# An adaLN block on eight cores: keys scaled after the transpose, second layer norm's first half moved forward, weights rounded by GpSimd DMAs

## Chip, cores and metric

One Trainium2 chip, all 8 cores, one launch. The metric is the device time in microseconds of the slowest core. Each core runs the same program on its own 512 tokens; nothing is exchanged between cores.

## What is computed

A transformer block with adaptive layer norm, batch 4, 1024 tokens of width 128, 512 keys, and a mixture of 8 experts (hidden width 512, top 2, exact GELU). Cut to what matters:

```
mod = silu(c) @ wmod                    # six vectors of 128 per batch: sa, ca, ga, sb, cb, gb
ga, gb = sign * max(|.|, 0.25)
h  = layernorm(x) * (1 + ca) + sa
s  = (h @ k.T) * scale[key]             # scale = every 256th row of h, one number per key
x  = x + ga * (softmax(s) @ v)
h  = layernorm(x) * (1 + cb) + sb
w  = softmax over the two largest of (h @ Wr + br)
x  = x + gb * sum_e w[e] * (gelu(h @ W1[e] + b1[e]) @ W2[e] + b2[e])
```

## The kernel before

The tokens of a core are 4 tiles of 128 (TT = 4), in two halves of two tiles. Every engine has its instruction order written out by hand, with semaphores between engines. "hi" and "lo" are a float32 value split into its rounding to fp32r and the rest; an expert matmul is three passes: lo weights by hi input, hi by hi, hi by lo.

- **Loads.** The SP queue issues `first`, `wm_first`, `k`, `late` (modulation weights, v, biases, router) and then the eight experts' weights `wraw` (L211, 512 KB each). `x` goes on ScalarE's queue.
- **Modulation and keys.** TensorE starts with filler matmuls (`fill`, L260: FILL_START = 6 before the first modulation product, FILL_KEYS = 4 before the first transposes), computes the first modulation columns (L274) and transposes the normalized scaling rows (L277) from which VectorE makes `kfac`, one factor per key (L596). ScalarE multiplies the keys by it (`ks`, L454, four tiles), TensorE transposes them, VectorE copies them to `kT` (L602).
- **Attention.** Normalized input is transposed in two halves (`turn_input`), ScalarE applies the modulation (`ht`, L459). `scores(t)` (L301) waits for both halves; `maxima(t)` on VectorE (L613); `exps(t)` (L464) and `probs_T(t)` (L469) on ScalarE; `turn_probs(t)` and `sums(t)` (L319) on TensorE. `ga` is built in five VectorE steps between the maxima and multiplied into v (`vg`, L633), for which `sums(0)` waits.
- **Second layer norm.** Per tile `residual` (L661), `statistics2`, `aggregate2`, per half `variances2`, `root(1, h)` on GpSimd (L238), `normalize2` (L680), `turn_input2(h)` on TensorE, `input2_T(h)` on ScalarE (`h2hi`, L486), `full_input` (L688) and `split_input` (`h2lo`, L694) on VectorE.
- **Experts.** `up` (L361, L362, L365) then 40 GELUs (L495), the split of the hidden units (L502 or L723, L730), `down` (L397 to L399), gate and sum on VectorE (L736, L742). Experts 0 and 1 are taken in halves of the tokens: `up_first` is expert 0, half 0; then `up(1, 0)`, `up(0, 1)`, `up(1, 1)`. Before `turn_input2(0)` TensorE has four more filler matmuls (FILL_NORM).
- **Rounding of the weights.** `hi_w` on VectorE for experts 0 and 1 (L619), on ScalarE for experts 2 to 7 (L448: 2 and 3 after attention, ahead of the GELU table load; 4 to 7 between the GELUs). `lo` halves are made on GpSimd for experts 0 and 1 (`split_w`, L248, four in a row and then `root(1, 0)`, `root(1, 1)`) and on VectorE for the others (`low_w`, L747).

ScalarE's order at the start of the experts, before the change:

```python
input2_T(0)
act.wait_ge(s["x2T_ps"], 2)
act.activation(x2T[:, :], ps_x2T[:, :], ACT.Copy).then_inc(s["acc_ready"], 1)
act.wait_ge(late_in, 16)
input2_T(1)
gelu(0, 0, 0)
```

Of the kernel before, what the change touches and what calls it, by code (L numbers as in the profile page):

```python
# [6 lines left out]
ALU = mybir.AluOpType  # L7
# [10 lines left out]
FILL_START, FILL_KEYS, FILL_NORM = 6, 4, 4  # L18


def adaln_block(nc, first, x, wm_first, k, late, w, gates, out):
# [34 lines left out]
    with ExitStack() as ctx:  # L56
# [30 lines left out]
        ks = sb("ks", [P, KC, D])  # L87
# [52 lines left out]
        ps_ht = (ps[3], ps[6])  # L140
# [11 lines left out]
        ps_fill, ps_fill2 = ps[5], ps[7]  # L152

        first_in, x_in, wm_first_in, k_in, late_in = map(sem, ("first_in", "x_in", "wm_first_in", "k_in", "late_in"))
        w_in = [sem(f"w_in{e}") for e in range(E)]
# [46 lines left out]
        with nc.Block() as block:  # L202
# [21 lines left out]
            def _(pool):  # L224
# [18 lines left out]

                def split_w(e, part):
# [5 lines left out]
                for e in range(2):  # L250
                    split_w(e, 0)
                    split_w(e, 1)
                root(1, 0)
                root(1, 1)

            @block.tensor
            def _(pe):
# [27 lines left out]
                turn_input(1)  # L285
                pe.wait_ge(s["ks_ready"], 1)
                turn(ps_k, ks[:, :, :]).then_inc(s["ks_ps"], 1)
                pe.wait_ge(late_in, 16)
                pe.matmul(ps_ga[:, 0:D], sil[:, 3:4].to_broadcast([P, P]), WM_GA, start=True, stop=True).then_inc(s["ga_ps"], 1)
                pe.wait_ge(s["ht_ready"], 1)  # L290
                for mo, wm in ((SB, WM_SB), (CB, WM_CB), (GB, WM_GB)):
                    mm = pe.matmul(ps_mod2[:, mo:mo + 1], wm, sil[:, 3:4], start=True, stop=True)
                mm.then_inc(s["mod2_ps"], 1)
# [9 lines left out]
                def turn_probs(t):  # L303
# [578 lines left out]
```

## Time and profile before

| | us |
|---|---|
| median of 2 runs (81.0 to 82.11) | 81.55 |
| the profiled execution's own time | 80.33 |
| its span, slowest core (core 1) | 78.8 |
| spans of the eight cores | 77.9 to 78.8 |
| outside the span | 1.5 |

The span runs from the first to the last instruction of a core; the execution's time adds what lies around it. The profiled execution was 1.2 us quicker than the median of the runs. In the profile a busy TensorE (PE) includes pipelined passes whose ends are modelled, so starts are the safer numbers; PEclk is the granted clock, 1.00 being 2.4 GHz.

### The profile page before, as it was taken

The page shows a single profiled execution, that of the slowest core. Times are in us where ns is not written, and L with a number is a line of the kernel's source. Part 1 is how long each engine was busy: PE and PEld are TensorE (multiplying, and loading weights), DVE is VectorE, ACT ScalarE, POOL GpSimd, SP SyncE. Part 2 cuts the span into 40 slices and gives each one's busy share as a digit, 9 for nine tenths or more (in the row PEclk, how much of TensorE's full clock was granted, in tenths as well). Part 3 has the DMA queues.
Part 4 walks back from the last instruction along what each step waited for, and adds up shares of the span by engine and source line. Part 5 has one row for each costly group of instructions (what it writes and reads, how often), then busy time and mean ns, then how long its engine had stood idle before and what let it go on. Part 6 is the DMA issues. An engine that isn't in the chain of part 4 may idle for free.

```text
span 78.8 us, 1487 instructions; the slowest of 8 cores (77.9 to 78.8 us)
## 1 busy us (share of the span) xinstructions
PE 66.0 (84%) x377; PEld 54.9 (70%) x377; DVE 60.5 (77%) x131; ACT 53.8 (68%) x90; POOL 9.1 (12%) x16
## 2 busy tenths in 40 slices
PE   0977599659993989999999999999999999989400
PEld 0955363329992979998998888787878787859300
DVE  0089366999875669989999567879689999879880
ACT  2510820794699299999599999999999999970000
POOL 3027003266633000000000000000000000000000
PEclk9999999999999999999999999999999999999995
DMA  0796999999810000000000689992000000000003
GB/s 0 215 154 186 278 349 304 327 302 324 308 44 0 0 4 0 0 0 0 8 9 3 75 145 288 227 252 87 0 0 0 4 0 0 0 0 0 0 0 133
DMA packets 3335, 7.93 MB, mean 101 GB/s; under 512 B 376, under 2 KB 888, under 8 KB 3328
## 3 DMA queue, kind: packets, MB, share of 16 engines
q1 hardware_dynamic: 3184, 7.58, 34.5%
q10 hardware_dynamic: 144, 0.26, 0.9%
q8 instruction: 3, 0.05, 0.3%
q14 instruction: 4, 0.03, 0.2%
HBM read 7.57 MB, written 0.28 MB: 100 GB/s over the span
## 4 chain that ended last, share of the span: by engine, by line
PE 64%; DMA 10%; issue 7%; DVE 7%; ACT 4%; SPq 2%; DVEq 1%; ACTq 0%
PE ps L361 10%; DMA late_sb<-late 10%; PE ps L365 10%; PE ps L362 9%; PE ps L397 7%; PE ps L399 7%; PE ps L398 7%; PE ps L319 5%; PE ps L301 2%; ACT gel L495 2%; PE ps L264 2%; DVE vg L633 2%; DVE acc L742 2%; ACT sphi L502 1%; PE ps L260 1%
## 5 line engine op out<-in xcount | busy, mean ns | idle before, releaser
L730 DVE TENSOR_TENSOR splo<-gel,sphi 128x1024 fp32r<-128x1024 f32 x16 | 19.6, 1223 | 5.0 <-ACT sphi L502 4.6
L495 ACT ACTIVATE gel<-ps,late_sb 128x512 f32<-128x512 f32 (+1 forms) x40 | 21.0, 606 | 0.2 <-PE ps L365 0.2
L361 PE MATMUL ps<-h2hi,wlo 128*128 128x512 f32 (+1 forms) x40 | 14.1, 356 | 1.6 <-ACT h2hi L486 1.3
L397 PE MATMUL ps<-sphi,wlo 128*128 128x256 f32 (+1 forms) x44 | 14.9, 339 | 0.3 <-issue 0.3
L399 PE MATMUL ps<-sphi,whi 128*128 128x256 f32 (+1 forms) x44 | 14.7, 333 | 0.0
L398 PE MATMUL ps<-splo,whi 128*128 128x256 f32 (+1 forms) x44 | 14.6, 332 | 0.0
L502 ACT ACTIVATE sphi<-gel 128x1024 fp32r<-128x1024 f32 x12 | 12.7, 1061 | 2.5 <-PE ps L399 0.8
L362 PE MATMUL ps<-h2hi,whi 128*128 128x512 f32 (+1 forms) x40 | 13.8, 349 | 0.0
L365 PE MATMUL ps<-h2lo,whi 128*128 128x512 f32 (+1 forms) x40 | 13.6, 352 | 0.0
L397 PEld LDWEIGHTS ps<-sphi,wlo 128*128 128x128 f32 x44 | 8.3, 188 | 1.9 <-issue 1.0
L361 PEld LDWEIGHTS ps<-h2hi,wlo 128*128 128x128 f32 x40 | 7.5, 188 | 2.9 <-issue 1.9
L398 PEld LDWEIGHTS ps<-splo,whi 128*128 128x128 f32 x44 | 8.3, 189 | 0.9
L399 PEld LDWEIGHTS ps<-sphi,whi 128*128 128x128 f32 x44 | 8.3, 188 | 0.9
L362 PEld LDWEIGHTS ps<-h2hi,whi 128*128 128x128 f32 x40 | 7.5, 189 | 1.0
L747 DVE TENSOR_TENSOR wlo<-wraw,whi 128x512 fp32r<-128x512 f32 x12 | 8.2, 681 | 0.0
L365 PEld LDWEIGHTS ps<-h2lo,whi 128*128 128x128 f32 x40 | 7.3, 188 | 1.1
L260 PE MATMUL ps<-ident 128*128 128x128 f32 x28 | 5.1, 346 | 1.9 <-POOL ident L228 1.9
L464 ACT ACTIVATE gel<-ps,nmax 128x512 f32<-128x512 f32 x4 | 2.8, 688 | 5.3 <-DVE nmax L613 5.3
L438 ACT ACT_TABLE_LOAD x4 | 5.1, 1283 | 1.6 <-POOL ident L226 1.6
L448 ACT ACTIVATE whi<-wraw 128x1024 fp32r<-128x1024 f32 x6 | 6.2, 1045 | 0.0
L248 POOL TENSOR_TENSOR wlo<-wraw,whi 128x512 fp32r<-128x512 f32 x4 | 5.1, 1268 | 8.3 <-DVE whi L619 8.3
L260 PEld LDWEIGHTS ps<-ident 128*128 128x128 f32 x28 | 4.6, 250 | 1.9 <-issue 1.9
(96 smaller groups left out, 81.3 us busy)
## 6 DMA issues: line engine op xcount, KB each, us to landing
wraw<-w SPq DMA_DIRECT2D x8, 512.0 KB, 12.1
gbc<-gates SPq DMA_DIRECT2D x8, 256.0 KB, 8.3
late_sb<-late SPq DMA_DIRECT2D x1, 540.0 KB, 7.8
x_sb<-x ACTq DMA_DIRECT2D x1, 256.0 KB, 3.3
k_sb<-k SPq DMA_DIRECT2D x1, 256.0 KB, 6.0
out<-outT SPq DMA_DIRECT2D x2, 128.0 KB, 1.9
wm_first_sb<-wm_first SPq DMA_DIRECT2D x1, 128.0 KB, 3.2
first_sb<-first SPq DMA_DIRECT2D x1, 64.5 KB, 3.1
```

The costliest lines, as they stand in the source:

```text
L260: pe.matmul(to[:, 0:P], ident[:, :], ident[:, :], start=True, stop=True)
L361: pe.matmul(ps_u[j][:, c], wlo[:, e, tile(j)], h2hi[:, c], start=True, stop=False)
L362: pe.matmul(ps_u[j][:, c], whi[:, e, tile(j)], h2hi[:, c], start=False, stop=False)
L365: pe.matmul(ps_u[j][:, c], whi[:, e, tile(j)], h2lo[:, c], start=False, stop=True).then_inc(s["u_ready"], 1)
L397: pe.matmul(to[:, c], lo, sphi[:, e % 2, j, c], start=(j == 0), stop=False)
L398: pe.matmul(to[:, c], hi, splo[:, e % 2, j, c], start=False, stop=False)
L399: mm = pe.matmul(to[:, c], hi, sphi[:, e % 2, j, c], start=False, stop=(j == HC - 1))
L448: act.activation(whi[:, e, :], wraw[:, e, :], ACT.Copy).then_inc(s["w_hi_act"], 1)
L495: act.activation(gel[:, e % 2, j, c], ps_u[j][:, c], ACT.Gelu, bias=b1c[:, n:n + 1]).then_inc(s["gel_ready"], 1)
L502: act.activation(split_part(sphi, e, part), split_part(gel, e, part), ACT.Copy).then_inc(s["sp_hi_act"], 1)
L730: dve.tensor_tensor(split_part(splo, e, part), split_part(gel, e, part), split_part(sphi, e, part).bitcast(F32), ALU.subtract).then_inc(s[ ...
L747: dve.tensor_tensor(wlo[:, e, c], wraw[:, e, c], whi[:, e, c].bitcast(F32), ALU.subtract).then_inc(s["w_lo_dve"], 1)
```

## The change

1. **Keys.** The raw keys are transposed as soon as they land; ScalarE copies the result (`kraw`). TensorE also turns each column of `kfac`, broadcast to 128 columns, into `ps_kcols`, and VectorE multiplies the two to `kT`. The four scalings on ScalarE and VectorE's copy go.
2. **First score.** `scores(t)` waits only for the half of `ht` that it reads; `turn_input(1)` and the `ga` product come after `scores(0)`, the second modulation product after `scores(1)`. On VectorE `kT` comes between `normalize(0)` and `normalize(1)`.
3. **ga** reads PSUM directly, in four steps instead of five, three of them ahead of `maxima(0)`. The signs of `gb` are worked out later, between the experts' splits.
4. **hi_w on VectorE** for experts 0 and 1 moves back by up to two maxima.
5. **Attention's end.** `sums(1)` comes before `turn_probs(2)`; VectorE does the statistics of tile 0 before `residual(1)`.
6. **Second layer norm.** `turn_input2(0)` comes ahead of `turn_residual(0)`, without fillers. `turn_input2(1)` moves from inside `up_first` to the middle of `up(1, 0)`. On ScalarE `input2_T(1)` comes after six GELUs instead of ahead of all. `full_input(1)` and `split_input(1)` follow `low_w(2, 0)`.
7. **Rounding of experts 2 to 7** leaves ScalarE: GpSimd issues a DMA for each from `w[e]` in HBM into the fp32r tile, 512 KB each, six in all.
8. FILL_START is 11 instead of 6.

```diff
-FILL_START, FILL_KEYS, FILL_NORM = 6, 4, 4
+FILL_START, FILL_KEYS = 11, 4
...
+                def round_by_dma(e):
+                    pool.dma_start(whi[:, e, :], w[e]).then_inc(whi_in[e], 16)
...
-                for e in range(2):
-                    split_w(e, 0)
-                    split_w(e, 1)
+                round_by_dma(2)
+                round_by_dma(3)
+                split_w(0, 0)
+                split_w(0, 1)
+                split_w(1, 0)
                 root(1, 0)
+                round_by_dma(4)
+                split_w(1, 1)
                 root(1, 1)
+                for e in range(5, E):
+                    round_by_dma(e)
...
+                pe.wait_ge(k_in, 16)
+                turn(ps_k, k_sb[:, :, :]).then_inc(s["kraw_ps"], 1)
                 fill(FILL_KEYS, ps_fill)
+                pe.wait_ge(s["kfac_ready"], 1)
+                for j in range(KC):
+                    mm = pe.transpose(ps_kcols[:, tile(j)], kfac[:, j:j + 1].to_broadcast([P, P]), ident[:, :])
+                mm.then_inc(s["kcols_ps"], 1)
...
                 scores(0)
+                turn_input(1)
+                pe.wait_ge(late_in, 16)
+                pe.matmul(ps_ga[:, 0:D], sil[:, 3:4].to_broadcast([P, P]), WM_GA, start=True, stop=True).then_inc(s["ga_ps"], 1)
                 scores(1)
+                for mo, wm in ((SB, WM_SB), (CB, WM_CB), (GB, WM_GB)):
+                    mm = pe.matmul(ps_mod2[:, mo:mo + 1], wm, sil[:, 3:4], start=True, stop=True)
+                mm.then_inc(s["mod2_ps"], 1)
                 scores(2)
                 turn_probs(0)
                 scores(3)
                 turn_probs(1)
                 sums(0)
+                sums(1)
                 turn_probs(2)
-                sums(1)
                 turn_probs(3)
...
+                turn_input2(0)
                 turn_residual(0)
-                fill(FILL_NORM, ps_fill2)
-                turn_input2(0)
                 turn_residual(1)
                 up_first()
+                up(1, 0, range(0, HB))
+                turn_input2(1)
+                up(1, 0, range(HB, HC))
                 logits(0)
-                up(1, 0)
                 up(0, 1)
...
+                act.wait_ge(s["kraw_ps"], 1)
+                act.activation(kraw[:, :], ps_k[:, :], ACT.Copy).then_inc(s["kraw_ready"], 1)
...
-                hi_w(2)
-                hi_w(3)
                 table(ACT.Gelu, 1)
...
                 input2_T(0)
+                act.wait_ge(late_in, 16)
+                for j in range(HC):
+                    gelu(0, j, 0)
+                gelu(1, 0, 0)
+                gelu(1, 1, 0)
+                input2_T(1)
+                gelu(1, 2, 0)
+                gelu(1, 3, 0)
                 act.wait_ge(s["x2T_ps"], 2)
                 act.activation(x2T[:, :], ps_x2T[:, :], ACT.Copy).then_inc(s["acc_ready"], 1)
...
                 normalize(0)
+                dve.wait_ge(s["kraw_ready"], 1)
+                dve.wait_ge(s["kcols_ps"], 1)
+                dve.tensor_tensor(kT[:, :], kraw[:, :], ps_kcols[:, :], ALU.mult).then_inc(s["kT_ready"], 1)
                 normalize(1)
```

VectorE's order from here to the experts, in words: the `ga` steps 1 to 3, `maxima(0)`, `ga` step 4, `maxima(1)`, three small copies of the second modulation, `hi_w(0, 0)`, `maxima(2)`, `vg`, `maxima(3)`, `hi_w(0, 1)`, `hi_w(1, 0)`, `hi_w(1, 1)`; then

```diff
                 inverses(0)
                 residual(0)
-                inverses(1)
+                statistics2(0)
                 residual(1)
-                statistics2(0)
                 statistics2(1)
                 aggregate2(0)
                 aggregate2(1)
                 variances2(0)
+                inverses(1)
                 residual(2)
+                normalize2(0)
                 statistics2(2)
-                normalize2(0)
                 residual(3)
                 statistics2(3)
+                full_input(0)
                 aggregate2(2)
                 aggregate2(3)
                 variances2(1)
-                full_input(0)
+                split_input(0)
                 normalize2(1)
-                split_input(0)
-                full_input(1)
-                split_input(1)
...
                 low_w(2, 0)
+                full_input(1)
+                split_input(1)
                 round_units(0, 0)
```

`low_w(e, part)` now waits for both DMAs of expert e, the raw one and the rounding one.

## Rows read from the trace of the kernel before

**Rows 1.** Page of core 1: its first line, and GB/s in 40 slices.

```profile
span 78.8 us, 1487 instructions; the slowest of 8 cores (77.9 to 78.8 us)
...
GB/s 0 215 154 186 278 349 304 327 302 324 308 44 0 0 4 0 0 0 0 8 9 3 75 145 288 227 252 87 0 0 0 4 0 0 0 0 0 0 0 133
```

**Rows 2.** Busy time by stretch, core 1: us, engines, PEclk, DMA share, GB/s.

```profile
24.00:26.00 2.00, 0.70 (x6) 0.50 (x6) 1.17 (x6) 1.75 (x4) 0.69 (x1) 1.00 0.00 0
30.00:70.00 40.00, 40.00 (x213) 33.84 (x212) 34.97 (x52) 37.30 (x57) 0.00 (x0) 1.00 0.23 54
```

**Rows 3.** Timeline, TensorE, core 1: start, us, engine, line, what, count [idle before].

```profile
1.93 2.90 PE L260 MATMUL ps<-ident 128*128 128x128 f32 x12 [1.93 <-POOL ident L228]
...
11.22 2.82 PE L301 MATMUL ps<-kT,ht 128*128 128x512 f32 x6
...
17.82 1.13 PE L319 MATMUL ps<-vg,gel 128*128 128x128 f32 x8 [1.05 <-DVE mod L637]
...
20.56 2.13 PE L319 MATMUL ps<-vg,gel 128*128 128x128 f32 x16
...
25.64 0.35 PE L361 MATMUL ps<-h2hi,wlo 128*128 128x256 f32 x1 [1.29 <-ACT h2hi L486]
...
29.91 0.30 PE L361 MATMUL ps<-h2hi,wlo 128*128 128x256 f32 x1
...
70.61 0.36 PE L397 MATMUL ps<-sphi,wlo 128*128 128x256 f32 x1 [0.28 <-issue]
```

**Rows 4.** Timeline, VectorE, core 1.

```profile
10.29 0.69 DVE L602 COPY kT<-ps 128x512 f32<-128x512 f32 x1 [1.72 <-PE ps L264]
...
12.44 0.43 DVE L619 CAST whi<-wraw 128x512 fp32r<-128x512 f32 x1 [0.72 <-DMA wraw<-w]
...
13.57 0.85 DVE L624 TENSOR_SCALAR ga<-ga 128x128 f32<-128x128 f32 x1
...
16.08 1.49 DVE L633 TENSOR_TENSOR vg<-late_sb,ga 128x512 f32<-128x512 f32 x1
...
18.69 1.04 DVE L619 CAST whi<-wraw 128x512 fp32r<-128x512 f32 x1
...
22.93 0.60 DVE L680 TENSOR_SCALAR xh<-x_sb,mv,rstd 128x128 f32<-128x128 f32 x2 [0.19 <-POOL rstd L238]
...
28.77 0.43 DVE L694 TENSOR_TENSOR h2lo<-h,h2hi 128x256 fp32r<-128x256 f32 x1 [0.17 <-DVE h L688]
```

**Rows 5.** Timeline, ScalarE, core 1.

```profile
21.31 1.99 ACT L448 ACTIVATE whi<-wraw 128x1024 fp32r<-128x1024 f32 x2
...
24.73 0.55 ACT L486 ACTIVATE h2hi<-ps,mod 128x256 fp32r<-128x256 f32 x1
...
27.32 0.57 ACT L486 ACTIVATE h2hi<-ps,mod 128x256 fp32r<-128x256 f32 x1 [1.56 <-PE ps L264]
27.78 4.47 ACT L495 ACTIVATE gel<-ps,late_sb 128x256 f32<-128x256 f32 x12
...
67.17 1.06 ACT L502 ACTIVATE sphi<-gel 128x1024 fp32r<-128x1024 f32 x1
```

**Rows 6.** Timeline, GpSimd, core 1.

```profile
15.76 1.27 POOL L248 TENSOR_TENSOR wlo<-wraw,whi 128x512 fp32r<-128x512 f32 x1 [1.42 <-DVE whi L619]
```

**Rows 7.** DMA issues, core 1: KB each, us to landing.

```profile
late_sb<-late SPq DMA_DIRECT2D x1, 540.0 KB, 7.8
...
k_sb<-k SPq DMA_DIRECT2D x1, 256.0 KB, 6.0
```

**Rows 8.** Core 7: TensorE's timeline, then its DMA of the keys.

```profile
7.09 2.08 PE L260 MATMUL ps<-ident 128*128 128x128 f32 x8
...
11.82 2.81 PE L301 MATMUL ps<-kT,ht 128*128 128x512 f32 x6
...
29.80 0.30 PE L361 MATMUL ps<-h2hi,wlo 128*128 128x256 f32 x1
...
k_sb<-k SPq DMA_DIRECT2D x1, 256.0 KB, 4.6
```

More of the change, by code:

```diff
@@ L151, in adaln_block @@
         ps_last = (ps_o[(E - 1) % NO], ps_o[E % NO])
-        ps_fill, ps_fill2 = ps[5], ps[7]
+        ps_fill = ps[5]
+        ps_kcols = ps[7]
         first_in, x_in, wm_first_in, k_in, late_in = map(sem, ("first_in", "x_in", "wm_first_in", "k_in", "late_in"))
         w_in = [sem(f"w_in{e}") for e in range(E)]
+        whi_in = {e: sem(f"whi_in{e}") for e in range(EARLY, E)}
         gbc_in = [sem(f"gbc_in{e}") for e in range(E)]
@@ L284, in _ @@
                 turn_input(0)
[L285 to L293, printed above, removed]
                 def scores(t):
+                    pe.wait_ge(s["ht_ready"], t // HT + 1)
                     if t == 0:
-                        pe.wait_ge(s["ht_ready"], 2)
                         pe.wait_ge(s["kT_ready"], 1)
@@ L377, in up_first, with up @@
                         up_rest(0, j, half(0))
[L379 removed]
+                def up(e, h=None, chunks=range(HC)):
                     c = slice(0, GT) if h is None else half(h)
@@ L384, in up @@
                     wait_low(pe, e, 0)
-                    for j in range(HC):
+                    for j in chunks:
                         pe.wait_ge(s["gel_ready"], chunks_up_to(e, j, h) - HC)
@@ L443, in _ @@
                 act.activation(sil[:, 0:1], c_col, ACT.Exp, scale=-1.0).then_inc(s["cexp"], 1)
-                def hi_w(e):
-                    act.wait_ge(w_in[e], 16)
-                    act.activation(whi[:, e, :], wraw[:, e, :], ACT.Copy).then_inc(s["w_hi_act"], 1)
-                act.wait_ge(k_in, 16)
-                act.wait_ge(s["kfac_ready"], 1)
-                for j in range(KC):
-                    op = act.activation(ks[:, j, :], k_sb[:, j, :], ACT.Copy, scale=kfac[:, j:j + 1])
-                op.then_inc(s["ks_ready"], 1)
+                act.wait_ge(s["kraw_ps"], 1)
+                act.activation(kraw[:, :], ps_k[:, :], ACT.Copy).then_inc(s["kraw_ready"], 1)
                 act.wait_ge(s["mod_ready"], 1)
@@ L528, in _ @@
                         round_units(2, j // HB)
-                hi_w(4)
                 for e in range(3, E):
@@ L619, in hi_w @@
                     dve.tensor_copy(whi[:, e, c], wraw[:, e, c]).then_inc(s["w_hi_dve"], 1)
-                hi_w(0, 0)
                 maxima(0)
-                dve.wait_ge(s["ga_step"], 2)
-                dve.tensor_scalar(ga[:, 2, :], ga[:, 2, :], 0.25, None, ALU.max).then_inc(s["ga_step"], 1)
-                maxima(1)
                 dve.wait_ge(s["ga_step"], 3)
@@ L628, in _ @@
                                          op0=ALU.add, op1=ALU.mult).then_inc(s["ga_ready"], 1)
-                hi_w(0, 1)
+                maxima(1)
+                dve.wait_ge(s["mod2_ps"], 1)
+                dve.tensor_copy(mod[:, SB:SB + 1], ps_mod2[:, SB:SB + 1])
+                dve.tensor_scalar(mod[:, CB:CB + 1], ps_mod2[:, CB:CB + 1], 1.0, None, ALU.add).then_inc(s["mod2_ready"], 1)
+                dve.tensor_copy(gsgn[:, 1:2], ps_mod2[:, GB:GB + 1]).then_inc(s["mod2_copied"], 1)
+                hi_w(0, 0)
                 maxima(2)
```

68 lines of the change are left out of this document (29 added, 39 removed).

## The prediction

> **What bounds the kernel now.** I read the spans and the transfer rate first [rows 1], then busy time by stretch, then the timelines of each engine, and the same places on another core. From 30 to 70 us TensorE is busy for 40.00 of 40.00 us at a granted clock of 1.00 [rows 2]: passes follow each other without a gap, and at 70.6 there is one gap of 0.28 us [rows 3]. Every pass after `up(0, 1)`, which starts at 29.91, is there after the change too, in the same order. So the time is: when `up(0, 1)` starts, plus a fixed body, plus the tail on VectorE. ScalarE is busy 37.3 of those 40 us [rows 2], but TensorE doesn't wait for it; freeing it of four weight roundings buys nothing there. What is left to win lies ahead of 29.91, where TensorE waits: 1.05 us ahead of `sums(0)` for `vg` and the modulation copy, 1.29 us for `h2hi` [rows 3].
>
> **Keys and first score.** On core 1 the keys land at 2.0 + 6.0 = 8.0 us, on core 7 at 2.0 + 4.6 = 6.6 [rows 7, 8]. A small pass costs 0.13 us (2.13 / 16) to 0.26 us (2.08 / 8) [rows 3, 8]. Core 1 after the change: four transposes to 8.6, eight filler passes to 9.7, four of `kfac` to 10.2, the product like the copy it replaces, 0.69 us [rows 4], to 10.9 or 11.0; `scores(0)` at 11.2, just where it is now [rows 3]. The path through ScalarE is gone, but the fillers now stand behind the landing of the keys. Core 7 isn't held by its keys; its `scores(0)` is at 11.82 because its fillers run at 0.26 us each [rows 8]. There, scalings and copies go, and eleven fillers (22 passes) keep TensorE busy: at 0.24 each (2.90 / 12) [rows 3] they end at 7.2, at the fast rate from the middle on nearer 6.3, against some 5.8 for the start of the first modulation product. I take `scores(0)` at 10.3 on such a core, bounds 9.9 and 11.8.
>
> **From the first score to sums(0).** Scores take 0.94 each (2.82 / 3) [rows 3]. After `scores(0)` come two transposes (0.25) and the `ga` product (0.3; `late` is there at 10.2 [rows 7]): 12.7 on core 1. VectorE then does three `ga` steps ahead of `maxima(0)`, with their waits about 1.0 us, so this maximum starts at 13.8; now it starts behind the cast of 12.44 + 0.43, at about 12.9 [rows 4]. Gained back: the `ga` step at 13.57 takes 0.85 us now because GpSimd is in a split; there it would take 0.2 [rows 4]. Then maxima to 15.3, copies, `hi_w(0, 0)` to 15.9, and GpSimd's split (1.27 us [rows 6]) runs 16.0 to 17.3. `vg` took 1.49 us now, ending 0.5 us after a split that ended at 17.03 [rows 4, 6]; queued the same way it ends at 17.7 or 17.8, and `sums(0)` starts at 17.9 against 17.82. Core 7, 0.9 us earlier: 17.0.
>
> The Trainium skill says in "SBUF — State Buffer", § Who interferes with whom, that a VectorE operation in a two-port mode, or with two SBUF inputs, and a GpSimd one that reads SBUF block each other for the whole instruction, in order of issue. By that rule `vg` would be free of the block only if the split were issued after it; the sum would be 0.9 us shorter, but the order written here puts `hi_w(0, 0)` ahead.
>
> **To LN2's first half.** Sums cost 8 passes each, about 0.9 (2.13 / 2 less overlap) [rows 3]. With `sums(1)` moved ahead of `turn_probs(2)`, nothing covers the copy of the third probabilities: about 0.5 us of stall, `sums(2)` ends near 22.2 and `sums(3)` near 23.0 (now 22.7). `normalize2(0)` stands behind `residual(2)`, so it can't end before 22.2 + 0.1 + 0.3 + 0.6 = 23.2. It also needs `root(1, 0)`, behind three splits and VectorE's last two casts; the cast at 18.69 took 1.04 instead of 0.43 us behind a split [rows 4], and I allow one such block: 23.2 to 23.7, against 22.93 + 0.60 = 23.53 [rows 4]. Call this time X. Core 7, 0.9 us earlier: 22.4 to 22.8.
>
> **From X to up(0, 1).** This is the part that I think is overlooked. Gained: ScalarE no longer rounds experts 2 and 3 (1.99 us at 21.31), whose end pushes the table load, and with it `h2hi(0)`, to 24.73 [rows 5]; now it starts at X + 0.7. That brings `up_first` forward by 0.6 from 25.64 [rows 3], and puts the rest passes at about X + 2.95: from the start of `h2hi` to the end of `h2lo` is 29.20 - 27.32 = 1.88 us [rows 4, 5], plus 0.35 for the aggregates put between. Lost: `h2hi(1)` now waits for six GELUs. First GELU X + 3.4, six at 4.47 / 12 = 0.37 [rows 5] to X + 5.6, `h2hi`, `h2`, `h2lo` 1.88 us, and 0.1: `up(0, 1)` at X + 7.6. Before, `h2hi(1)` ran at 27.32 ahead of the GELUs and its `h2lo` was ready at 29.20, 0.7 us before TensorE wanted it. TensorE's own work in between (about 4.5 us of passes) is done by X + 6. So `up(0, 1)` starts at 30.8 to 31.3 on core 1 against 29.91, at 30.0 to 30.4 on core 7 against 29.80 [rows 8]. The new wait is TensorE's, for `h2lo` of half 1, some 1.5 us; behind it stands the whole body.
>
> **GpSimd.** Each DMA that it issues stalls its queue. No row shows one; the nearest are SP's, whose transfers land 6.0 and 7.8 us after issue [rows 7], which says little of the issue itself, and the split of 1.27 us [rows 6]. I take 1 us, bounds 0.1 and 3. The first two are issued at 8 us, long before the splits. The third stands before `split_w(1, 1)` and `root(1, 1)`: 22.9 + 1 + 1.3 + 0.7 = 25.9, and X + 4.9 would be soon enough for `normalize2(1)` to end, so up to 2.4 us per issue is covered. The last three come after everything.
> The Trainium skill's "DMA: Bandwidth & Descriptors", § Anatomy of one DMA, gives 2.0 us plus bytes over 436 GB/s, an estimate of 3.2 us to landing for these 512 KB, of which issue is a small part.
>
> **Transfers.** Six times 512 KB join the eight of the raw weights, and 512 KB take 1.6 us at the 302 to 349 GB/s of that stretch [rows 1]. The raw weights of expert 0 landed at 12.4 [rows 4] and are wanted at 15.5 (14.6 on core 7). Two rounding transfers in the way, at an equal share, put off its last 1.5 us of data by as much, and at worst put 1 MB ahead, another 3.2 us: 13.9 to 15.6. Just covered. The rounded experts 2 and 3 are wanted after 29.
>
> **The rest.** `x2T`, the signs of `gb` (four small steps) and `low_w(2, 0)` are moved beside TensorE's body, where VectorE is busy 35 of 40 us [rows 2]: nothing. Without FILL_NORM and with gaps TensorE was still granted 1.00 in the stretch with 1.29 us idle [rows 2]. Tail: the end goes through ScalarE's last roundings, of which the first starts at 67.17 [rows 5]. ScalarE has lost its weight roundings by then, but the GELU ahead of it waits for TensorE's fixed body, so at most a few tenths: I take 0.2, bounds 0 and 0.5.
>
> **Sum.** Core 1: +0.9 to +1.4, less 0.2. Core 7: +0.2 to +0.6, less 0.2. The slowest of eight will be one whose keys land late, as one in eight does here: +0.7 us. Against the profiled 80.33 that is 81.0; the median of the runs is 1.2 higher, so 82.2.
>
> **Rivals.**
> - *The front pays (faster).* If the splits and casts don't block each other, scores start at 9.9 on all cores and X falls by 1.5 to 22.0: `up(0, 1)` at 29.6, total -0.5; with `vg` free of the split, another 0.9: -1.4 to -2.0. For it: core 7's late first score. Against: the six GELUs, and core 1's keys. Chance 0.18, half of it beyond 2% (1.6 us).
> - *The rounding transfers hold up the raw weights (slower).* Place: `hi_w(0, 0)` on VectorE, with `maxima(2)`, `vg` and `maxima(3)` queued behind it, and `hi_w(1, 0)` ahead of the residuals. It decides once expert 0 lands after 15.5 (14.6). If a casting transfer takes twice the time of a plain one, 3.2 becomes 6.4 and expert 0 lands up to 18.5: +3 on top of +0.7. For it: `maxima(0)` already waits 0.72 us for this landing [rows 4]. Against: an equal share suffices. Chance 0.17, price +1.8 to +3.7. The Trainium skill, same page, § Queues, rings and completion order, has each DMA engine alternate between queues by packet; by that rule the raw weights keep half, and the landing is 13.9.
> - *GpSimd's DMA issue takes over 2.4 us*, as VectorE's casts and normalizations lock it out: `root(1, 1)` late, +0.5 to +2. Chance 0.06.
> - *TensorE idles into its 1.2 GHz level* before `up(0, 1)`: small passes at 0.26 instead of 0.13, +1.5 to +3. Chance 0.05.
>
> **How the numbers follow.** Forecast 0.54: 82.2, own range 81.5 to 83.2. With the rivals' near halves the range is 80.7 to 84.1. Within 2% is what a measurement of this kernel tells from no change. Faster: half of the front rival, 0.09. Slower: 0.17 + 0.05 of GpSimd and clock + 0.04 of the forecast's upper end = 0.26. Same: 0.65.
>
> **What would show it.** `scores(0)` near 11 on cores with late keys and near 10.3 on others; `sums(0)` near 17.9; first LN2 transposes at 23.5; `h2hi(0)` about 0.7 us sooner; `up(0, 1)` waiting over 1 us for `h2lo` L694 and starting at or after 30; no gap from there to 70. A start of `up(0, 1)` before 29.5 on the slowest core would prove me wrong, and so would a body with gaps.

## The result: slower, ratio 1.077

| | before | after |
|---|---|---|
| median of the runs, us | 84.99 (10 runs) | 86.78 (11 runs) |
| ratio of the undisturbed runs | | 1.077 [1.070, 1.084] |
| profiled execution, us | 80.33 | 86.7 |
| its span, us (all cores) | 78.8 (77.9 to 78.8) | 85.1 (82.1 to 85.1) |

In some executions of any of these kernels the cores of a die show a lower granted clock and take some per cent longer (disturbed executions); medians and the single profiles of b2, b4, c1, c3, d1 and d2 hold such executions, ratios leave them out. The forecast was 82.2 us, range 80.7 to 84.1, so the time fell outside. As a ratio, over the 81.55 us of the kernel before from which it was worked out, the forecast was about 1.008; measured is 1.077. The cores make two groups in the span: 0, 3, 4 and 7 at 84.5 to 85.1 us, the others at 82.1 to 83.2.

TensorE's waits in the timeline of the slowest core, 0, of the changed kernel (start, us, engine, line, what, count [idle before it and what ended that]), to be held against [rows 3]:

```profile
1.94 5.03 PE L271 MATMUL ps<-ident 128*128 128x128 f32 x22 [1.94 <-POOL ident L230]
10.93 1.10 PE L309 MATMUL ps<-kT,ht 128*128 128x512 f32 x2 [0.92 <-ACT ht L466]
15.71 0.63 PE L275 MATMUL ps<-ident,gel 128*128 128x128 f32 x4 [0.86 <-ACT gel L471]
18.31 2.02 PE L328 MATMUL ps<-vg,gel 128*128 128x128 f32 x16 [0.67 <-DVE vg L638]
21.60 2.02 PE L328 MATMUL ps<-vg,gel 128*128 128x128 f32 x16 [0.40 <-ACT gel L476]
26.05 0.41 PE L275 MATMUL ps<-ident,xh 128*128 128x128 f32 x2 [2.42 <-DVE xh L673]
27.53 0.36 PE L376 MATMUL ps<-h2hi,wlo 128*128 128x256 f32 x1 [0.62 <-ACT h2hi L491]
34.58 0.38 PE L376 MATMUL ps<-h2hi,wlo 128*128 128x256 f32 x1 [1.65 <-DVE h2lo L687]
```

`sums(0)` is only 0.5 us late against 17.82. Then come two waits: 2.42 us for the normalized half 0, and 1.65 us for `h2lo` of half 1 ahead of `up(0, 1)`, which starts at 34.58 instead of 29.91. The first has its cause on VectorE and GpSimd, same core:

```profile
23.12 0.35 DVE L654 SCALAR_TENSOR_TENSOR x_sb<-ps,rinv,x_sb 128x128 f32<-128x128 f32 x1 [0.17 <-DVE rinv L649]
23.81 2.09 DVE L673 TENSOR_SCALAR xh<-x_sb,mv,rstd 128x128 f32<-128x128 f32 x2 [0.33 <-POOL rstd L240]
```

```profile
16.13 1.27 POOL L253 TENSOR_TENSOR wlo<-wraw,whi 128x512 fp32r<-128x512 f32 x1 [5.96 <-DVE whi L623]
19.09 2.68 POOL L253 TENSOR_TENSOR wlo<-wraw,whi 128x512 fp32r<-128x512 f32 x2 [1.69 <-DVE whi L623]
22.99 0.71 POOL L240 TENSOR_TENSOR rstd<-veps,mhalf 128x2 f32<-128x2 f32 x1 [1.23 <-DVE veps L668]
23.66 0.59 POOL L247 DMA_DIRECT2D whi<-w  x1
24.28 1.27 POOL L253 TENSOR_TENSOR wlo<-wraw,whi 128x512 fp32r<-128x512 f32 x1
28.47 0.87 POOL L240 TENSOR_TENSOR rstd<-veps,mhalf 128x2 f32<-128x2 f32 x1 [2.92 <-DVE veps L668]
29.30 1.66 POOL L247 DMA_DIRECT2D whi<-w  x3
```

The pair of `normalize2(0)` took 0.60 us before [rows 4] and takes 2.09 now; it ends 0.35 us behind GpSimd's `split_w(1, 1)` (24.28 + 1.27 = 25.55). In the kernel before, that split was done before the root. (The first two rows are the earlier splits, one beside `vg` and two beside VectorE's casts.)

What the waits do to TensorE is in its busy time by stretch (us, TensorE, its weight loads, VectorE, ScalarE, GpSimd, then the granted clock, the DMA engines' busy share and GB/s). Core 0, then core 2:

```profile
24.00:28.00 4.00, 1.33 (x10) 1.12 (x11) 3.30 (x8) 0.56 (x1) 1.53 (x2) 0.99 0.69 205
28.00:31.00 3.00, 2.92 (x15) 2.66 (x14) 1.84 (x6) 1.45 (x4) 2.49 (x4) 0.50 0.00 0
31.00:34.50 3.50, 1.94 (x16) 1.84 (x15) 1.24 (x3) 2.85 (x7) 0.00 (x0) 0.95 0.85 220
34.50:38.00 3.50, 3.42 (x17) 3.45 (x18) 3.29 (x4) 1.90 (x4) 0.00 (x0) 0.54 0.80 232
...
42.00:70.00 28.00, 28.00 (x142) 23.34 (x141) 23.64 (x33) 23.41 (x31) 0.00 (x0) 1.00 0.27 76
```

```profile
31.00:34.50 3.50, 1.84 (x18) 1.78 (x17) 2.13 (x4) 2.35 (x7) 0.00 (x0) 1.00 1.08 293
34.50:38.00 3.50, 3.50 (x32) 3.50 (x31) 3.19 (x11) 3.22 (x9) 0.00 (x0) 1.00 0.23 56
```

A granted 0.50 is the 1.2 GHz level. Core 0 is at it twice, each time behind one of the two waits; from 34.5 it finishes 17 matmuls in 3.5 us where core 2, back at 2.4 GHz (1.00), finishes 32. Cores 3 and 7 fell twice as core 0 did, core 4 once for 6.8 us, and the others once for 3.4 us: those are the two groups of spans. The waits themselves were on every core: 2.42 us on all eight, and a second of 1.65 us also on the cores that did not fall behind it (1.09 on core 4). From 42 us on the body is as gapless as before.

### The profile page after: what moved, and what is told of

Same layout as the page of the kernel before. It is cut to its first block, busy times and chain, and to the rows that moved or that the text cites. A ratio compares the mean times of both kernels' runs of the same rounds, so it can differ in the third digit from the quotient of the medians.

```text
span 85.1 us, 1509 instructions; the slowest of 8 cores (82.1 to 85.1 us)
## 1 busy us (share of the span) xinstructions
PE 70.1 (82%) x383; PEld 59.7 (70%) x383; DVE 62.1 (73%) x131; ACT 49.9 (59%) x81; POOL 12.9 (15%) x22
## 3 DMA queue, kind: packets, MB, share of 16 engines
q1 hardware_dynamic: 3184, 7.58, 30.8%
## 4 chain that ended last, share of the span: by engine, by line
PE 62%; DVE 13%; issue 12%; ACT 6%; POOL 1%; DVEq 1%; ACTq 0%; POOLq 0%
PE ps L376 10%; PE ps L380 9%; PE ps L377 9%; PE ps L271 7%; PE ps L411 7%; PE ps L413 7%; PE ps L412 7%; DVE whi L623 3%; ACT gel L500 2%; DVE nmax L618 2%; PE ps L275 2%; DVE acc L733 2%; ACT h2hi L491 1%; PE ps L309 1%; ACT sphi L507 1%
## 5 line engine op out<-in xcount | busy, mean ns | idle before, releaser
L500 ACT ACTIVATE gel<-ps,late_sb 128x512 f32<-128x512 f32 (+1 forms) x40 | 22.5, 599 | 8.1 <-PE ps L380 7.5
L376 PE MATMUL ps<-h2hi,wlo 128*128 128x512 f32 (+1 forms) x40 | 15.5, 389 | 2.3 <-DVE h2lo L687 1.6
L377 PE MATMUL ps<-h2hi,whi 128*128 128x512 f32 (+1 forms) x40 | 15.1, 379 | 0.0
L380 PE MATMUL ps<-h2lo,whi 128*128 128x512 f32 (+1 forms) x40 | 14.6, 380 | 0.0
L507 ACT ACTIVATE sphi<-gel 128x1024 fp32r<-128x1024 f32 x12 | 12.7, 1061 | 2.4 <-PE ps L413 0.8
L376 PEld LDWEIGHTS ps<-h2hi,wlo 128*128 128x128 f32 x40 | 8.6, 215 | 3.8 <-issue 2.9
L377 PEld LDWEIGHTS ps<-h2hi,whi 128*128 128x128 f32 x40 | 8.7, 218 | 1.0
L380 PEld LDWEIGHTS ps<-h2lo,whi 128*128 128x128 f32 x40 | 8.5, 222 | 1.1
L271 PEld LDWEIGHTS ps<-ident 128*128 128x128 f32 x30 | 5.7, 294 | 1.9 <-issue 1.9
L309 PE MATMUL ps<-kT,ht 128*128 128x512 f32 x8 | 4.2, 613 | 0.9 <-ACT ht L466 0.9
L328 PE MATMUL ps<-vg,gel 128*128 128x128 f32 x32 | 4.0, 280 | 1.1 <-DVE vg L638 0.7
(98 smaller groups left out, 82.2 us busy)
```

The costliest lines, as they stand in the source:

```text
L271: pe.matmul(to[:, 0:P], ident[:, :], ident[:, :], start=True, stop=True)
L376: pe.matmul(ps_u[j][:, c], wlo[:, e, tile(j)], h2hi[:, c], start=True, stop=False)
L377: pe.matmul(ps_u[j][:, c], whi[:, e, tile(j)], h2hi[:, c], start=False, stop=False)
L380: pe.matmul(ps_u[j][:, c], whi[:, e, tile(j)], h2lo[:, c], start=False, stop=True).then_inc(s["u_ready"], 1)
L500: act.activation(gel[:, e % 2, j, c], ps_u[j][:, c], ACT.Gelu, bias=b1c[:, n:n + 1]).then_inc(s["gel_ready"], 1)
L507: act.activation(split_part(sphi, e, part), split_part(gel, e, part), ACT.Copy).then_inc(s["sp_hi_act"], 1)
```

## The experiments

All edits are to the changed kernel unless another is named. Spans are of the profiled execution; ratios are to the kernel before on the same chip.

### What stalls normalize2(0)

**Only the DMA moved away** (`a1_dma_behind_root`):

```
-                round_by_dma(4)
                 split_w(1, 1)
                 root(1, 1)
-                for e in range(5, E):
+                for e in range(4, E):
```

> The changed kernel with GpSimd's third rounding DMA (expert 4) moved behind root(1, 1); the split of expert 1's second half stays ahead of it. In the changed kernel VectorE's normalization of the first half (two instructions, 0.60 us before the change) takes 2.09 us, 23.81 to 25.90, while GpSimd is in that DMA's issue (23.66 to 24.25) and then in the split (24.28 to 25.55). Theory A (the split blocks the normalization, the DMA's issue only puts the split later or blocks a part): the pair takes 1.3 to 1.6 us, TensorE's wait for it falls from 2.4 to about 1.8, slowest span 85.1 to about 84.5. Rival B (the DMA's issue blocks it): the pair falls to 0.6 to 0.8 us and the span by 1.5 or more. Rival C (the extra transfers, not GpSimd's queue, slow everything): the pair stays at 2.1.

**Only the split moved away** (`a2_split_behind_root`):

```
-                split_w(1, 1)
                 root(1, 1)
+                split_w(1, 1)
```

> The changed kernel with the split of expert 1's second half moved behind root(1, 1); the third rounding DMA stays ahead of it. Theory A: the normalization pair takes 0.6 us, or up to 1.2 if the DMA's issue also blocks the first instruction; TensorE's wait for it falls from 2.4 to about 1.0 to 1.5 us, the slowest span by 1.3 us, more if one stretch at the lower granted clock goes as well (another 1 to 1.6). Rival B: the pair stays above 1.8 us. Rival C: nothing moves. The split then ends near 29, still over 10 us before it is wanted.

Measured: 86.45 us (no ratio; spans 82.2 to 84.5) for the first, ratio 1.046 [1.039, 1.054] (spans 81.6 to 82.7) for the second. First the two rows of the first kernel's slowest core, then those of the second's:

```profile
23.97 1.46 DVE L672 TENSOR_SCALAR xh<-x_sb,mv,rstd 128x128 f32<-128x128 f32 x2 [0.34 <-POOL rstd L240]
```

```profile
23.84 1.25 POOL L253 TENSOR_TENSOR wlo<-wraw,whi 128x512 fp32r<-128x512 f32 x1
```

```profile
23.21 0.60 DVE L673 TENSOR_SCALAR xh<-x_sb,mv,rstd 128x128 f32<-128x128 f32 x2 [0.34 <-POOL rstd L240]
27.35 1.22 DVE L673 TENSOR_SCALAR xh<-x_sb,mv,rstd 128x128 f32<-128x128 f32 x1 [0.69 <-POOL rstd L240]
```

```profile
23.06 0.59 POOL L247 DMA_DIRECT2D whi<-w  x1
...
27.22 1.26 POOL L253 TENSOR_TENSOR wlo<-wraw,whi 128x512 fp32r<-128x512 f32 x1
```

Without the DMA, the split starts 0.4 us earlier and the pair ends 0.34 us behind it (25.09 and 25.43), as before the edit. Without the split, the DMA still beside it, the pair is 0.60. So the split alone costs VectorE 0.86 us, the DMA alone nothing, and the two in a row 1.49 us.

The single instructions show more. The first of the pair takes 0.35 us unhindered and 0.47 beside the DMA alone. In the changed kernel it starts at 23.81, 0.15 us behind the start of the DMA's issue and 0.47 us ahead of the split, and still ends only at 25.64, 0.09 us behind the split; the second then takes its usual 0.34. Why an instruction that started ahead of the split was held to its end isn't shown; it needs both, as each move alone shows. Moved behind the root, the split stalls the next pair (1.22 us for one 128x128).

The Trainium skill states the rule in "SBUF — State Buffer", § Who interferes with whom: a VectorE operation in a two-port mode and a GpSimd one share a pair of ports, whoever issues first has it for the whole instruction, and the other is blocked. The 1.46 us without the DMA agree: there the split started 0.13 us ahead of VectorE's instruction, which ended 0.09 us behind it. The 2.09 us do not follow from it as it stands, since there VectorE's instruction started first; the measurement decides.

With TensorE's wait at 0.93 us instead of 2.42, no core fell behind it any more; four fell once later (at 32 to 36 us), and their spans are 82.6 to 82.7 against 81.6 to 82.3.

### What the granted clock costs

**Filler matmuls in the two waits** (`a3_fillers`):

```
+                fill(8, ps_kcols)
                 turn_input2(0)
...
+                fill(6, ps[2])
                 up(0, 1)
```

> The changed kernel with eight filler matmuls ahead of the second layer norm's first transposes and six ahead of up(0, 1), both in TensorE's idle time (2.4 and 1.65 us). In the changed kernel the granted clock is 0.50 (the 1.2 GHz level) for 3.4 us on every core and again for 3.4 us on cores 0, 3, 4 and 7, whose spans are 84.5 to 85.1 against 82.1 to 83.2. Theory A (TensorE's idle time lets the clock fall): granted 1.00 throughout, the 256-column passes 0.12 us apart instead of 0.21, the normalization pair still 2.09 us, slowest span down by 2 to 2.7 us to about 82.5 to 83. Rival (the clock falls through something other than idle TensorE, such as transfers or load on the chip): the 0.50 stretches stay and the span with them.

Measured: ratio 1.051 [1.045, 1.058], spans 82.0 to 83.1, clock 1.00 on every core from 20 to 42 us, while the pair was still 2.10 us. So the clock alone is worth 2 us of the slowest core; its `up(0, 1)` starts at 34.01, and no core runs its passes at 1.2 GHz. From the end of `normalize2(0)` to `down(0)` it is now 11.3 us on every core. In the changed kernel that stretch is 11.8 to 12.0 us on the cores that fell once for 3.4 us, 12.7 on core 4, and 13.6 on the three that fell twice: the first fall cost some 0.5 us, the second most of the rest.

**Half 1's order as before** (`a4_h2hi_first`: `turn_input2(1)` back inside `up_first`, `h2hi(1)` ahead of the GELUs):

```
 up_first():   + turn_input2(1)  ahead of the wait for h2_split
               - up(1, 0, range(0, HB)); turn_input2(1); up(1, 0, range(HB, HC))
               + up(1, 0)        ahead of up(0, 1)
 ScalarE:      + input2_T(1)     ahead of the eight gelu(e, j, 0)
 VectorE:      low_w(2, 0) behind full_input(1), split_input(1)
```

> The changed kernel with the order of the second half of the second layer norm as it was before the change: transposes inside up_first, h2hi(1) ahead of all GELUs, h2 and h2lo ahead of low_w(2, 0). Theory A (h2hi(1) behind six GELUs costs as much as the prediction's chain said): up(0, 1) starts 1.0 to 1.6 us sooner than at 34.58 on core 0 and its wait for h2lo of 1.65 us is gone; slowest span 83.5 to 84.1, or lower if the second stretch at the lower clock goes with the wait. Rival (the order is worth nothing, since the transposes of half 1 then wait for its late normalization inside up_first and hold up the rest passes): up(0, 1) within 0.4 us of where it was, span 84.7 to 85.1.

Measured: 1.060 [1.055, 1.065], spans 82.7 to 84.0. `h2lo` of half 1 starts at 32.65 instead of 33.80, but TensorE now waits 1.27 us (both on core 2) inside `up_first` for half 1's normalization, and seven of the eight cores stay at 0.50 for 6.8 to 10.2 us in all. What the order is worth with the clock kept, this run doesn't tell.

### Combining

`b1_late_and_fillers`: the split and all DMAs from expert 4 on behind `root(1, 1)`, `fill(6, ...)` at both places. 

> The changed kernel with both the split of expert 1's second half and the third rounding DMA behind root(1, 1), and six filler matmuls ahead of the first transposes of the second layer norm and six ahead of up(0, 1). Theory: the costs of GpSimd's block (2.09 instead of 0.60 us) and of the lower clock add up without overlap, once GpSimd's alone is worth 1.5 us. Fillers alone gave a slowest span of 83.1, so 81.6, ratio to the kernel before about 1.03. What is left (2.6 us) is then the order: up(0, 1) at 7.6 us after the normalization of half 0 ends, as the prediction had it, near 32.0. Rival (something else, such as the extra transfers, holds the chain): the pair at 0.60 and the span still above 82.5.

Measured: 1.048 [1.041, 1.055], spans 81.1 to 82.7. The expectation missed: the clock stayed at 1.00, but the split, now at 28.63, stalled half 1's pair (28.77, 1.48 us).

`b2_and_order`: the same with half 1's order undone and no filler inside `up_first`. 

> As the run before it in this list, and the order of the second layer norm's half 1 as before the change (transposes inside up_first, h2hi(1) ahead of all GELUs, h2 and h2lo ahead of low_w(2, 0)). Theory (the six GELUs ahead of h2hi(1) cost about 0.8 us net, since half 1's normalization then ends near 28.3 and its transposes hold up the rest passes): up(0, 1) near 31.2 instead of 32.0, slowest span about 80.8. Rival (the six GELUs are the whole rest): up(0, 1) near 30 and the span near that of the kernel before. Rival (they cost nothing): span as without this edit.

Measured: 1.076 [1.068, 1.084]. Missed again: TensorE stood 2.43 us in `up_first` for half 1's stalled pair, and all cores fell to 0.50 for 3.4 to 7 us. Only this wait is read from its profile.

`c1_split_first_and_fillers`:

```
                 split_w(1, 0)
+                split_w(1, 1)
                 root(1, 0)
-                round_by_dma(4)
-                split_w(1, 1)
                 root(1, 1)
```

with the DMAs behind, `fill(5, ...)` ahead of `turn_input2(0)` and of `up(0, 1)`. 

> The changed kernel with split_w(1,1) issued ahead of root(1,0) on GpSimd, where the engine was idle, all four rounding DMAs behind root(1,1), and 5 + 5 filler matmuls ahead of turn_input2(0) and up(0,1). Theory (the split stalls whichever normalization of VectorE it lies beside, and the clock falls in the waits that follow): neither pair of normalizations is stalled, 0.60 us each instead of 2.1 or 1.5; normalize2(0) ends near 24.4 us, up(0,1) starts at 31.6 to 32.0 us, the granted clock stays at 1.00 from 20 to 42 us, slowest span near 81.3 us, ratio 1.03 to 1.04. Rival (the loss lies ahead of the normalizations, in keys and first score): the pairs are short but the ratio stays at 1.045 or more.

`c2_split_first_order_fillers`: the same, half 1's order undone, six fillers ahead of `turn_input2(0)`, five inside `up_first` ahead of `turn_input2(1)`, none ahead of `up(0, 1)`. 

> The same with half 1's order as in the kernel before (turn_input2(1) inside up_first, h2hi(1) ahead of the six GELUs, its splits ahead of the later ones) and five fillers ahead of that turn_input2(1), six ahead of turn_input2(0). Theory: with the clock kept, the six GELUs ahead of h2hi(1) are worth 0.5 to 0.9 us: up(0,1) near 31.0 us, span near 80.8 us, 0.6 us under its neighbour in this call. Rival: TensorE waits in up_first for half 1's normalization instead, and nothing is gained or up to 1 us lost.

Measured: 1.031 [0.990, 1.073] and 1.023 [1.003, 1.044]; medians 84.36 and 82.89 us, spans of c2 80.1 to 81.3. Both pairs are 0.60 us on every core of either, and the clock is 1.00 from 20 to 42 us. These intervals overlap, but the traces tell what the order is worth: from the end of `normalize2(0)` to `down(0)` it is 11.3 us on every core of c1 and 11.0 on every core of c2, so 0.36 us. In c2 the three faults that the traces had shown are gone, and 2% are left.

### Casting DMAs alone, keys alone, starting fillers

`b3_before_casting_dmas`: the kernel before with `hi_w` of ScalarE replaced by `round_by_dma`. 

> The kernel before with one part of the change: experts 2 to 7 rounded by GpSimd's DMAs, the first two issued after root(0, 1), the other four after root(1, 1), and no rounding on ScalarE. Theory (TensorE is the bound from 30 to 70 us; ScalarE's freed time counts only where its two roundings push the GELU table load): h2hi(0) starts about 0.6 us sooner, up(0, 1) up to 0.5 us sooner, the body has no gap in either kernel, span down by 0.2 to 0.7 us, ratio 0.990 to 0.998. Rival (the recorded one, transfers hold up the raw weights of experts 0 and 1): hi_w(0, 0) waits longer than 0.72 us and the kernel is slower by up to 2 us. Rival (the body gains from a free ScalarE): 2 us or more faster.

Measured: 0.996 [0.992, 1.001], spans 77.6 to 78.7. `h2hi(0)` starts 0.4 us earlier and the end moves by nothing that can be measured: the casting DMAs are free and buy nothing.

`b4_before_keys_only`: the kernel before with the keys, `kfac`, `ga` and first-score part of the change, six starting fillers as before. 

> The kernel before with another part alone: raw keys transposed and scaled in transposed form, scores(0) after half 0 of ht, the ga product after it and the second modulation product after scores(1); six starting fillers, ga in five steps and the casts where they were. Theory: scores(0) about as early as before on a core whose keys land late and up to 1 us earlier on others, but hi_w(0, 0), which waits for its raw weights at about 12.4, and the ga product behind scores(0) keep vg and sums(0) within 0.3 us of 17.8: ratio 0.997 to 1.006. Rival (an earlier first score carries through): sums(0) near 17.0 and 0.8 us faster. Rival (the later ga product carries through): sums(0) near 18.4 and 0.6 us slower.

Measured: 1.051 [1.041, 1.062]; missed. TensorE on its slowest core, 7, whose keys came last:

```profile
8.69 1.08 PE L265 MATMUL ps<-ident,k_sb 128*128 128x128 f32 x4 [2.24 <-DMA k_sb<-k]
9.57 1.91 PE L261 MATMUL ps<-ident 128*128 128x128 f32 x8
11.28 1.06 PE L284 MATMUL ps<-ident,kfac 128*128 128x128 f32 x4
...
13.68 2.05 PE L299 MATMUL ps<-kT,ht 128*128 128x512 f32 x2 [0.91 <-ACT ht L460]
```

Two halves of a score take 2.05 us where core 0 takes 1.10: the passes run at half speed until some 17 us, and the first score is 3.7 us later than core 0's (10.00). Of these, 1.8 us are its keys, which landed that much later than core 0's. A second loss is on all cores: from first score to `sums(0)` it is 8.0 to 9.3 us, 5.9 to 6.6 before, as the first maximum now stands behind the `ga` product. So even core 0, with its first score at 10.00, reaches `sums(0)` only at 18.27 (17.82 before).

`c3_six_starting_fillers`:

```
-FILL_START, FILL_KEYS = 11, 4
+FILL_START, FILL_KEYS = 6, 4
```

> The changed kernel with 6 starting filler matmuls instead of 11. Theory (how much TensorE has done by the time the keys are in sets when its passes go from twice the time to the normal one): the passes stay 0.4 us for 128x512 until 12 to 17 us on several cores, the first score and ga come later there, slowest core 2 to 5 us longer, ratio 1.10 or more. Rival (the late keys alone were the cause in the run of the kernel before with the key part): no difference from the changed kernel, 1.07 to 1.08.

Measured: median 88.93 us against 81.89 of the kernel before (no ratio; the changed kernel had 86.40 to 87.48 us in its own runs, this one 87.46 to 89.36). After the keys the eight fillers take 1.62 to 1.92 us on all cores, 1.06 with eleven starting fillers, and `sums(0)` starts at 18.8 to 19.8 (17.0 to 18.6). The five extra fillers belong to the key part. The size missed: `sums(0)` is 1.3 us later on the mean of the cores, the span 1.4 us longer (84.1 to 86.8), where 2 to 5 us were expected. From 27 us on four cores are at 0.50 for 6.8 us and one for 10.2 us in all, the other three for 3.4; how much of the 1.4 us is the fillers' and how much that clock's isn't separated.

### Where the last 2% of c2 go

`c4_before_vg_ahead_of_split`, to the kernel before with the casting DMAs:

```
                 maxima(1)
-                hi_w(0, 1)
                 maxima(2)
...              (vg, mod2 copies)
-                hi_w(1, 0)
+                hi_w(0, 1)
                 maxima(3)
-                hi_w(1, 1)
+                hi_w(1, 0)
...              (split_input(0))
+                hi_w(1, 1)
```

and `split_w(1, 1)` on GpSimd behind `root(1, 1)`. 

> The kernel before with the casting DMAs (2 and 3 behind root(0,1), 4 to 7 behind root(1,1)), hi_w(0,1) behind vg on ScalarE and VectorE, and hi_w(1,0), hi_w(1,1) and split_w(1,1) later, so that no GpSimd split lies beside vg. Theory (the split stalls vg as it stalls the normalization): vg takes about 0.6 us instead of 1.49, sums(0) starts near 16.8 us instead of 17.8, up(0,1) about 0.9 us earlier, ratio 0.985 to 0.99. Rival (sums(0) waits for its maxima or the casts anyway, or the deferred casts come back as waits at up or down): ratio 0.995 to 1.01.

`d2_before_vg_again`, the same kernel again. 

> The kernel before with the casting DMAs and with no split beside vg, once more for a narrower interval. Theory: ratio 0.965 to 0.98, as vg is 0.68 us instead of 1.49 and the order behind it moves up by 1.0 to 1.4 us. Rival: the first measurement gained by its kernel before being disturbed, and the ratio comes out at 0.985 to 1.0.

Measured: 0.975 [0.959, 0.990], then 0.979 [0.971, 0.987]; spans 76.3 to 78.1. It beats both kernels. `vg`, core 0:

```profile
15.33 0.68 DVE L633 TENSOR_TENSOR vg<-late_sb,ga 128x512 f32<-128x512 f32 x1
16.00 0.41 DVE L620 CAST whi<-wraw 128x512 fp32r<-128x512 f32 x1
```

0.68 us, as against 1.49 [rows 4] beside a split. The kernel before had the same collision all along.

`d1_changed_casts_behind_vg`, c2 with the same moves (`split_w(1, 1)` behind `root(1, 1)` too):

```
-                hi_w(0, 0)
                 maxima(2)
...              (vg)
+                hi_w(0, 0)
                 maxima(3)
...
-                hi_w(1, 1)
...              (normalize2(1))
+                hi_w(1, 1)
```

> The changed kernel as mended last (splits out of the way of normalizations, order of half 1 as before, fillers) and the casts hi_w(0,0), hi_w(0,1) and hi_w(1,0) behind vg, hi_w(1,1) behind the second normalization, split_w(1,1) behind root(1,1): no split beside vg, and one cast fewer ahead of the first root of half 0. Theory (what the mended kernel still loses, some 2.5 us of span, is vg beside a split and the casts ahead of the first root): vg takes 0.68 us instead of 1.5, sums(0) starts 0.8 us earlier at the same first score, root(1,0) 4.2 us behind sums(0) instead of 4.9, slowest span 79.5 us, ratio 0.99 to 1.00. Rival (it is lost in keys, first score and what comes of them): less than 0.7 us gained, ratio 1.015 or more. If the keys and the first score of the change were worth something by themselves, it would come out at or under the kernel before with the same casts, in this same call.

Measured: 1.022 [1.014, 1.030]. Read on core 2, span 79.5: the steps came as expected (`vg` 0.68, `root(1, 0)` 4.26 us behind `sums(0)`), the result missed. The gain was given back by two things in its trace: the six fillers ended 0.9 us after the normalized half was there, and `root(1, 1)` stood 4.7 us behind `root(1, 0)`, as the change has put `variances2(1)` behind `full_input(0)`, which waits for ScalarE's `h2hi(0)`.

`e1_variances_ahead`, to d1:

```
                 statistics2(3)
-                full_input(0)
                 aggregate2(2)
                 aggregate2(3)
                 variances2(1)
-                split_input(0)
+                full_input(0)
                 normalize2(1)
+                split_input(0)
```

> The changed kernel as mended last, and VectorE's order in the second norm of half 1 as before: aggregate2(2), aggregate2(3), variances2(1), then full_input(0), normalize2(1), split_input(0). Theory (variances2(1) behind full_input(0) makes half 1's norm wait for h2hi of half 0): root(1,1) 2.8 us behind root(1,0) instead of 4.7, the transposes of half 1 at least 1.2 us earlier, up(1,0) 1.0 us earlier at the same sums(0), spans near 78.5 us, ratio 1.00. Rival (keys, first score): at most 0.3 us, ratio 1.015 or more.

`e2_variances_ahead_few_fillers`: `fill(6, ...)` to 1, `fill(5, ...)` to 2. 

> The same with 1 filler matmul instead of 6 ahead of the transposes of half 0 and 2 instead of 5 ahead of those of half 1; in the run before the fillers ended 0.9 us after the normalized half was there. Theory: another 0.5 to 0.9 us earlier, spans near 77.7 us, ratio 0.985 to 0.99, the granted clock stays up since no wait of TensorE in this stretch is over 1 us. Rival: the clock falls again on some cores, and the ratio is 1.01 or more.

Measured: 1.012 [1.007, 1.016] and 0.997 [0.992, 1.002], each less than expected, in the expected direction. Starts on core 0 in us (the first matmul of each step in TensorE's timeline):

| | first score | sums(0) | up_first | down(0) | span | span - down(0) |
|---|---|---|---|---|---|---|
| before | 11.94 | 17.82 | 25.63 | 33.23 | 78.7 | 45.5 |
| after | 10.93 | 18.31 | 27.53 | 39.50 | 85.1 | 45.6 |
| c2 | 11.06 | 18.43 | 26.39 | 35.70 | 81.3 | 45.6 |
| e1 | 10.27 | 16.84 | 24.88 | 33.56 | 79.2 | 45.6 |
| e2 | 10.38 | 16.94 | 24.25 | 32.38 | 78.1 | 45.7 |
| c4 | 11.53 | 16.32 | 23.61 | 31.48 | 77.0 | 45.5 |

The last column is the body with the tail: the same in all. e2 against c4 is what the rest of the change (keys, first score, the end of attention, half 0's order, and the fillers it needs) is worth: a first score 1.15 us sooner, `sums(0)` 0.62 us later. From score to sums is 6.56 us on every core of e2 and 4.79 on seven of eight in c4, since the change puts the three `ga` steps, with their waits, between the first score and `maxima(0)`:

```profile
9.36 0.69 DVE L603 TENSOR_TENSOR kT<-kraw,ps 128x512 f32<-128x512 f32 x1 [0.94 <-PE ps L293]
...
12.03 0.29 DVE L607 TENSOR_SCALAR ga<-ps 128x128 f32<-128x128 f32 x1 [1.47 <-PE ps L333]
12.43 0.29 DVE L609 SCALAR_TENSOR_TENSOR ga<-ga,ps 128x128 f32<-128x128 f32 x1
12.83 0.23 DVE L612 TENSOR_SCALAR ga<-ga 128x128 f32<-128x128 f32 x1
13.35 0.69 DVE L616 TENSOR_REDUCE nmax<-ps 128x1 f32<-128x512 f32 x1 [0.29 <-issue]
```

That is e2's VectorE, core 0: the first maximum starts at 13.35, 3.0 us after the start of the score that it reads; in c4 on the same core it is 1.2 us (11.53 and 12.73). How much of the 0.62 us a maximum ahead of the `ga` steps would give back wasn't tried.

## Why the prediction was wrong, step by step

- **Bound and body: right.** Body and tail from `down(0)` are 45.5 us before and 45.6 after; the freed ScalarE bought nothing (casting DMAs alone: 0.996). The tail gained none of the 0.2 us.
- **Keys, first score: about right.** 10.93 on core 0, forecast 11.2 with late keys and 10.3 without; the spread over cores is 9.64 to 11.20. One size was off: on core 0 and three others the eleven fillers ran at the slow rate to their end, 5.03 us (4.05 to 4.93 on the rest).
- **sums(0): right**, 18.31 for 17.9, and for the reason given: `vg` (L638) started at 16.43 and took 1.51 us beside the split of 16.13 to 17.40.
- **X: this step failed.** The text said that `normalize2(0)` ends at 23.2 to 23.7, with one cast allowed for a block. It ended at 25.9, 2.2 us behind the range. Of these, 0.7 us are a later start: the pair began at 23.81, right behind the root (22.99 + 0.71), where an end by 23.7 asked for 23.1; `sums(0)` was 0.4 late, and VectorE's three casts took 2.17 us beside the two splits of 19.09 to 21.77, with one block allowed. The larger part is the pair itself, 2.09 us for 0.60. The part on GpSimd put the split at 22.9 + 1 and asked only whether `root(1, 1)` is late; the rule on blocking, which the text had applied to `vg`, wasn't applied to the normalization, which the reordered queue put beside the split. The price was 1.49 us on VectorE; the two moves show it: 0.86 us for the split by itself, the rest for the split behind a DMA's issue, with the mechanism of that last part left open.
- **X to up(0, 1): the wait right, the size short.** It waits 1.65 us for `h2lo` (1.5 forecast). But from X it is 8.7 us, not 7.6. With the clock kept (a3) it is 8.0, so 0.7 us are the first fall: the sixth GELU ends at X + 6.3 in the changed kernel and at X + 5.7 in a3, for X + 5.6 forecast. Of the other 0.4 us, the most is the first pass, which starts 0.35 us behind the end of `h2lo` for 0.1 assumed.
- **"Without FILL_NORM ... still granted 1.00": failed.** The row with 1.29 us idle said nothing of waits of 2.42 and 1.65. The fall was a rival at 0.05, +1.5 to +3 us: the fillers show 2 us, in that range. It should have hung on X: the longer wait is what brought it.
- **Order of variances2(1):** the 0.35 us put down for "the aggregates put between" was the cost of their instructions, not of the wait for `h2hi(0)` that now lies ahead of them. Hidden behind six GELUs in the changed kernel, it is part of the 1% between d1 and e1.
- **Rivals on the front, on transfers and on GpSimd's DMA issue: refuted.** The first score came early (9.64 to 11.20) and didn't carry through: `up(0, 1)` was at 34.58, not 29.6. `hi_w(0, 0)` starts at 15.50 with no wait for weights, and one DMA issue is 0.59 us for 1 assumed.

Against the forecast's range for a late-key core, 30.8 to 31.3, `up(0, 1)` at 34.58 is 3.3 to 3.8 later: about 2.2 from X and 1.1 from X on. A further 1.6 us is the second stretch at 1.2 GHz behind it. `down(0)` came 6.3 us later than before, as did the end. By stretches of core 0 these are 0.5 us up to `sums(0)`, 1.9 from there to X, 1.6 from X to `down(0)` with the clock kept (11.3 in a3 for 9.7 before), and 2.3 for the clock.

## What to carry to other kernels

When an edit moves an instruction on VectorE or GpSimd, list for every operation with large SBUF operands on the one what the other is issuing beside it, in the new order, and price each meeting from a row where the two met before (here 1.49 against 0.68 us, in plain view in the old trace). Then ask of each wait that this adds to TensorE whether its clock survives, since the fall may cost more than the wait. An operation got earlier is worth nothing if what was put between it and its reader is longer than the gain: compare start to start at the last common point.

## What the runs showed of the hardware

- In the changed kernel the granted clock went to 0.50 behind waits of TensorE of 2.42 us on all eight cores, and behind one of 1.65 us on three of the eight; without the DMA (a1) behind one of 1.80 or 1.66 us on seven of eight, without the split (a2) behind waits of 1.41 to 1.48 us on four of eight. From 20 us on it stayed at 1.00 in the kernel before with waits up to 1.30 us, and in b4 with waits of 1.38 to 1.49. Cores with the same program and the same waits differ in how often and how long they fall (3.4 to 6.8 us in all in the changed kernel), which makes 2 us.
- At the start the granted clock doesn't tell the speed: all rows of the changed kernel read 1.00 to 20 us, yet on core 0 the first 22 passes take 5.03 us, 0.23 apart, and the 8 behind the keys 1.06, 0.13 apart. With six starting fillers instead of eleven (c3) those 8 take 1.62 to 1.92.
- A casting DMA issued by GpSimd holds its queue 0.59 us, three of them 1.66. A VectorE pair beside it took its usual 0.60 us, though the first instruction of it took 0.47 instead of 0.35; a split issued right behind such a DMA held a VectorE instruction that had started 0.47 us ahead of that split, 1.84 us instead of 0.35. Casting 512 KB took 7.2 us to land.
